# Cross attention: clip left out, mask added beside the layernorm, three rounding buffers; second expert layer: 79 tiles, not 80

**Profiler page.** How to read it: one execution, slowest core, us unless ns; L and a number is a source line. 1 busy time by engine, 2 the same in 40 slices (tenths; PEclk the granted TensorE clock), 3 DMA queues, 4 the chain that set the end, 5 groups by cost and what they waited for, 6 DMA issues and landing times. The chain is left out here.

```text
span 1675.0 us, 19042 instructions
## 1 busy us (share of the span) xinstructions
PE 1355.2 (81%) x5751; PEld 809.5 (48%) x5753; DVE 525.0 (31%) x1366; ACT 406.9 (24%) x691; POOL 663.6 (40%) x621
## 2 busy tenths in 40 slices
PE   0138999599999999990699899789559999999996
PEld 0016676255554555540455577656335555555553
DVE  7885774011111111114410466456301111111110
ACT  3532331011111111111534111223013223323331
POOL 0561477433333333324230343046515445555553
PEclk9967999799999999995699999789869999999998
DMA  9106320189999999964430000753176555555543
GB/s 374 65 0 236 146 85 1 33 311 382 360 386 376 364 378 358 389 212 160 163 141 1 13 1 0 305 120 81 47 173 99 88 99 95 90 91 91 100 73 48
DMA packets 91390, 273.57 MB, mean 163 GB/s; under 512 B 27020, under 2 KB 29836, under 8 KB 77728
## 3 DMA queue, kind: packets, MB, share of 16 engines
q1 hardware_dynamic: 60592, 217.91, 35.1%
q0 software_dynamic: 30720, 54.69, 18.4%
HBM read 224.17 MB, written 52.90 MB: 165 GB/s over the span
## 5 line engine op out<-in xcount | busy, mean ns | idle before, releaser
L1688 PE MATMUL bank<-e_gate_up,x_res 128*128 x640 | 223.5, 493 | 0.8 <-ACT x_res L1734 0.8
L1649 POOL DMA_INDIRECT out<-x_res,e_entries x80 | 126.0, 1575 | 223.9 <-ACT x_res L1746 159.7
L1417 POOL DMA_INDIRECT total<-e_y,e_targets x64 | 91.9, 1435 | 191.5 <-ACT e_y L1513 176.8
L1708 PE MATMUL bank<-e_down,x_res 96*128 x320 | 154.0, 604 | 16.9 <-DMA e_down<-in_down 16.3
L1462 PE MATMUL bank<-e_gate_up,e_xT 128*64 128x352 f32 x1024 | 159.3, 463 | 0.7 <-ACT e_xT L1504 0.7
L505 PE MATMUL bank<-r_xnT,s_gate_up 128*128 128x256 f32 (+2 forms) x640 | 151.5, 396 | 7.3 <-DVE x_res L537 7.3
L1688 PEld LDWEIGHTS bank<-e_gate_up,x_res 128*128 128x128 f32 x640 | 117.0, 193 | 66.6 <-issue 4.3
L505 PEld LDWEIGHTS bank<-r_xnT,s_gate_up 128*128 128x128 f32 (+2 forms) x640 | 114.9, 183 | 39.7 <-issue 12.1
L514 PE MATMUL bank<-s_down,s_hT 128*128 128x512 f32 (+2 forms) x256 | 122.0, 618 | 10.3 <-DVE s_hT L532 10.3
L630 POOL DMA_INDIRECT list<-r_entries,r_slots x96 | 95.0, 989 | 84.3 <-DVE r_entries L853 56.2
L1462 PEld LDWEIGHTS bank<-e_gate_up,e_xT 128*64 128x64 f32 x1024 | 79.3, 138 | 83.1 <-issue 61.2
(11 more groups left out here) (278 smaller groups left out, 1880.7 us busy)
## 6 DMA issues: line engine op xcount, KB each, us to landing
e_gate_up<-in_gate_up SPq DMA_DIRECT2D x64, 1408.0 KB, 9.1
e_down<-in_down SPq DMA_DIRECT2D x32, 1024.0 KB, 12.4
e_down_rest<-in_down_rest SPq DMA_DIRECT2D x32, 384.0 KB, 13.5
e_gate_up<-in_gate_up SPq DMA_DIRECT2D x16, 768.0 KB, 16.6
total<-xa_zeros SPq DMA_DIRECT2D x32, 256.0 KB, 5.4
rows<-r_normed SPq DMA_DIRECT2D x32, 256.0 KB, 3.8
e_down<-in_down SPq DMA_DIRECT2D x16, 384.0 KB, 14.5
x_res<-in_x SPq DMA_DIRECT2D x4, 1024.0 KB, 9.6
```

Of the source, the lines that this page charges most:

```text
L1417: nc.gpsimd.indirect_dma_start(out=dram[f"total0_{e}"], out_offset=bass.IndirectOffsetOnAxis(ap=targets[i][:, e:e + 1], axis=0), in_=y[i][ ...
L1649: nc.gpsimd.indirect_dma_start(out=total, out_offset=bass.IndirectOffsetOnAxis(ap=entries[:, j, 0:1], axis=0), in_=y[j % 2], in_offset=Non ...
L1688: last = nc.tensor.matmul(bank[j % 2][:, 0:2 * W], xT[j % 2][:, k, :], gate_up[:, bass.ds(e * (KC * 2 * W) + k * 2 * W, 2 * W)], start=(k ...
L1708: last = nc.tensor.matmul(bank[6 + j % 2][:], hT[0:w, c, :], down[:, bass.ds(e * (NP * D) + c * D, D)], start=(c == 0), stop=(c == NP - 1))
```

**Timings so far.**

| what | value |
|---|---|
| median of 3 runs | 1671.63 us (1670.79 to 1677.07) |
| profiled execution: time, span | 1676.8 us, 1675.0 us |
| granted TensorE clock, mean | 0.93 |
| PE busy | 1355.2 us (81%) |
| DVE / ACT / POOL busy | 525.0 / 406.9 / 663.6 us |
| stretch 60 to 130 us: DVE, POOL, PE busy | 62.3, 49.9, 22.3 us |
| stretch 1300 to 1600 us: PE busy | 285.3 us |

**Reference program.**

```python
def fp8_quant_dequant(x):                       # over the whole tensor
    scale = 448.0 / max(max(abs(x)), 1e-12)
    q = clip(x * scale, -448.0, 448.0).astype(float8_e4m3fn)
    return q.astype(float32) / scale
def L0_xattn(input, weight, bias):              # per batch: 512x512 @ 512x512
    return einsum('bmk,bkn->bmn', fp8_quant_dequant(input), fp8_quant_dequant(weight)) + bias
def L1_ffn(x):                                  # 2048 tokens, 16 experts, top 4, inner width 192
    scores = sigmoid(x @ router_w.T)
    idx = top_k(scores + e_bias, 4); w = scores[idx] / sum(scores[idx])
    routed = sum over chosen e of w_e * (silu(x @ gate_e.T) * (x @ up_e.T)) @ down_e.T
    return routed + silu(x @ sg.T) * (x @ su.T) @ sd.T
x = x + L0_xattn(layernorm(x), context, mask)   # the mask is the bias
x = x + L0_ffn(layernorm(x))
x = x + L1_xattn(layernorm(x), context, context)
x = x + L1_ffn(layernorm(x))
```

**Change tried.** The clips behind the subtraction go, on both engines. The mask is loaded ahead of the context, and GpSimd adds it to each tile of `x` as soon as the tile is normed, in program order ahead of the all-reduce of the maxima. The buffers `t`, `tb` and `m` become three sets. `N_TILES1` falls from 80 to (8192 + 16 * 127) // 128 = 79, the most tiles that any routing can need; the final waits count odd and even tiles apart.

```diff
-N_TILES1 = T * K1 // P + E1
+N_TILES1 = (T * K1 + E1 * (P - 1)) // P
-        t = sb("t", [P, 2, TB * D])            # tb and m alike
+        t = sb("t", [P, 3, TB * D])
 # sync: x of four batches, then
+                sp.dma_start(mask[:], ...).then_inc(mask_in, 16)
                 ... context of four batches
-                sp.dma_start(mask[:], ...).then_inc(mask_in, 16)
 # gpsimd
+                pool.wait_ge(mask_in, 16)
+                for n in range(NT):
+                    pool.wait_ge(normed, n + 1)
+                    nc.gpsimd.tensor_tensor(x[:, n, :], x[:, n, :], mask[:, n // TB, :], ALU.add).then_inc(masked, 1)
                 pool.wait_ge(row_max, 1)
                 nc.gpsimd.partition_all_reduce(amax[:], amp[:], P, bass.bass_isa.ReduceOp.max).then_inc(all_max, 1)
-                pool.wait_ge(mask_in, 16)
-                pool.wait_ge(normed, NT)
                 for b in range(B):
                     for i, dst in (...):
                         pool.wait_ge(lifted, i + 1)
                         ...
-                        nc.gpsimd.tensor_tensor(dst[:, HALF:], t[:, i % 2, HALF:], m[:, i % 2, HALF:],
-                                                ALU.subtract).then_inc(lowered, 1)
-                        pool.wait_ge(lowered, i + 1)
-                        nc.gpsimd.tensor_scalar(dst[:, HALF:], dst[:, HALF:], FP8_MAX, -FP8_MAX, ALU.min,
-                                                ALU.max).then_inc(quantised_b, 1)
-                    for n in range(TB * b, TB * b + TB):
-                        nc.gpsimd.tensor_tensor(x[:, n, :], x[:, n, :], mask[:, n // TB, :], ALU.add).then_inc(masked, 1)
+                        nc.gpsimd.tensor_tensor(dst[:, HALF:], t[:, i % 3, HALF:], m[:, i % 3, HALF:],
+                                                ALU.subtract).then_inc(quantised_b, 1)
 # scalar, multiply_scale(i, src, s)
-                    if i >= 2:
-                        act.wait_ge(quantised, i - 1)
-                        act.wait_ge(quantised_b, i - 1)
+                    if i >= 3:
+                        act.wait_ge(quantised, i - 2)
+                        act.wait_ge(quantised_b, i - 2)
 # vector, quantise(i, dst): waits alike, then
-                    link(nc.vector.tensor_tensor(dst[:, 0:HALF], t[:, i % 2, 0:HALF], m[:, i % 2, 0:HALF],
-                                                 ALU.subtract))
-                    nc.vector.tensor_scalar(dst[:, 0:HALF], dst[:, 0:HALF], FP8_MAX, -FP8_MAX, ALU.min,
-                                            ALU.max).then_inc(quantised, 1)
+                    nc.vector.tensor_tensor(dst[:, 0:HALF], t[:, i % 3, 0:HALF], m[:, i % 3, 0:HALF],
+                                            ALU.subtract).then_inc(quantised, 1)
 # expert_tiles1, gpsimd
-                    pool.wait_ge(added[i], 8 * n_tiles)
+                    pool.wait_ge(added[i], 16 * ((n_tiles + 1 - i) // 2))
```

More of the change, by code:

```diff
@@ L122, in cross_attention @@
         qxT = sb("qxT", [P, 2, KC, P], BF16)
-        t = sb("t", [P, 2, TB * D])
-        tb = sb("tb", [P, 2, TB * D], BF16)
-        m = sb("m", [P, 2, TB * D], BF16)
+        t = sb("t", [P, 3, TB * D])
+        tb = sb("tb", [P, 3, TB * D], BF16)
+        m = sb("m", [P, 3, TB * D], BF16)
         identb = sb("identb", [P, P], BF16)
@@ L157, in cross_attention @@
         lifted = pg.sem("xa_lifted")
-        lowered = pg.sem("xa_lowered")
         HALF = TB * D * 9 // 16
@@ L179, in _ @@
                                  pg.dram["x"][b].rearrange("(n p) d -> p n d", p=P)).then_inc(x_in[b], 16)
+                sp.dma_start(mask[:], pg.dram["mask"].rearrange("p (b d) -> p b d", b=B)).then_inc(mask_in, 16)
                 for b in range(B):
@@ L182, in _ @@
                                  pg.dram["context"][b].rearrange("(n p) d -> p n d", p=P)).then_inc(c_in[b], 16)
-                sp.dma_start(mask[:], pg.dram["mask"].rearrange("p (b d) -> p b d", b=B)).then_inc(mask_in, 16)
                 for layer in range(2):
@@ L232, in multiply_scale @@
                 def multiply_scale(i, src, s):
-                    if i >= 2:
-                        act.wait_ge(quantised, i - 1)
-                        act.wait_ge(quantised_b, i - 1)
-                    nc.scalar.activation(tb[:, i % 2, :], src, ACT.Copy, scale=s)
-                    nc.scalar.activation(t[:, i % 2, :], src, ACT.Copy, scale=s).then_inc(scaled, 1)
+                    if i >= 3:
+                        act.wait_ge(quantised, i - 2)
+                        act.wait_ge(quantised_b, i - 2)
+                    nc.scalar.activation(tb[:, i % 3, :], src, ACT.Copy, scale=s)
+                    nc.scalar.activation(t[:, i % 3, :], src, ACT.Copy, scale=s).then_inc(scaled, 1)
                 act.wait_ge(scale_ready, 1)
@@ L300, in quantise @@
                     v.wait_ge(scaled, i + 1)
[L301 to L304, removed]
+                    if i >= 3:
+                        v.wait_ge(quantised_b, i - 2)
+                    bits = tb[:, i % 3, :].bitcast(mybir.dt.uint16)
+                    link(nc.vector.tensor_scalar(m[:, i % 3].bitcast(mybir.dt.uint16), bits, EXPONENT_BITS, None,
                                                  ALU.bitwise_and))
-                    link(nc.vector.tensor_scalar(m[:, i % 2], m[:, i % 2], MIN_NORMAL, SNAP, ALU.max, ALU.mult))
-                    nc.vector.tensor_tensor(t[:, i % 2, :], t[:, i % 2, :], m[:, i % 2], ALU.add).then_inc(lifted, 1)
+                    link(nc.vector.tensor_scalar(m[:, i % 3], m[:, i % 3], MIN_NORMAL, SNAP, ALU.max, ALU.mult))
+                    nc.vector.tensor_tensor(t[:, i % 3, :], t[:, i % 3, :], m[:, i % 3], ALU.add).then_inc(lifted, 1)
                     v.wait_ge(lifted, i + 1)
-                    link(nc.vector.tensor_tensor(dst[:, 0:HALF], t[:, i % 2, 0:HALF], m[:, i % 2, 0:HALF],
-                                                 ALU.subtract))
-                    nc.vector.tensor_scalar(dst[:, 0:HALF], dst[:, 0:HALF], FP8_MAX, -FP8_MAX, ALU.min,
-                                            ALU.max).then_inc(quantised, 1)
+                    nc.vector.tensor_tensor(dst[:, 0:HALF], t[:, i % 3, 0:HALF], m[:, i % 3, 0:HALF],
+                                            ALU.subtract).then_inc(quantised, 1)
                 def add(n):
@@ L1644, in add @@
                     for i in range(2 if j >= 2 else 0):
-                        n_before = pool.value_load(pg.tile_after[0:1, i, j:j + 1], min_val=16, max_val=8 * n_tiles)
+                        n_before = pool.value_load(pg.tile_after[0:1, i, j:j + 1], min_val=16, max_val=16 * ((n_tiles + 1) // 2))
                         pool.wait_ge(added[i], n_before)
```

**After the run.** Faster: a run takes 0.97% less time than it did.

| what | before | after |
|---|---|---|
| median of 6 runs each | 1672.57 us | 1656.07 us (1649.46 to 1662.21) |
| ratio after / before, 95% interval | | 0.9903 (0.9876 to 0.993) |
| profiled execution: span | 1675.0 us | 1647.7 us |
| all-reduce of the maxima starts | 44.64 us | 49.54 us |
| last product addition of the cross attention ends | 136.41 us | 124.67 us |

The account below looks back on a forecast made before the run. VectorE was taken to set the cross attention's rounding stage, and TensorE's back-to-back work the tile's cost. 1671.6 - 9 (clip) - 4 (mask and third buffer) - 4.5 (tile) = 1654 us, 1647 to 1662 us in 8 cases of 10.

Parts of the forecast that it names:

- The clip: Cross attention's rounding: removing the 2.02 us clip returns 0.9 us as waiting, so 1.1 us per block, eight blocks about 9 us.
- The mask in the layernorm stretch: Layernorm stretch: mask additions, 2.25 us or less each, nearly fit into GpSimd's idle 43.36 us; no loss expected.
- collision as its way to a slower kernel: Layernorm stretch: mask additions collide with VectorE's statistics and maxima, all-reduce 24 us later, 1678 us; slower by over 0.5%: chance 0.02.
- Mask and third buffer out of the rounding: Cross attention's rounding: mask additions leaving, and a third buffer letting ScalarE scale ahead, together gain 4 us.
- The tile: Second expert layer: one tile fewer, costing 4.96 us on TensorE back to back, takes 4.5 us off.

**Why the prediction was right in the total and wrong in two of its terms.**

The main cause of the gain is the clip. With the clip put back on both engines, and all else as changed, the rounding stretch (from the all-reduce of the maxima to the last product addition of the cross attention) grew from 75.13 to 86.68 us, by 11.55 us, and the kernel took 0.9985 of the time before (0.9969 to 1.0002) instead of 0.9903. The rest of the gain is the tile: the kernel before with 79 tiles alone took 0.9977 (0.996 to 0.9994), 3.8 us less. The moved mask and the third buffer bring next to nothing: with the mask additions put back the kernel took 0.9872 of the time before (0.984 to 0.9905), with two buffers 0.9896 (0.9862 to 0.9931), and both intervals overlap with that of the changed kernel. The cross attention ends 11.7 us earlier, and 11.7 + 3.8 = 15.5 us meet the measured 16 us.

- **The clip, forecast 9 us, measured 11.55.** The step was: the clip's 2.02 us are largely a wait for GpSimd's subtraction, the next block's first operation will wait in its place, so 0.9 us come back in each of eight blocks. The wait is real: with the clip gone, that first operation takes 2.37 us instead of 1.42. With the subtraction wholly on VectorE, it took 0.69 us, and a clip of 2048 columns 0.69 us, where one of 1152 had taken 2.02 beside GpSimd. The 1.1 us left in such a block are 0.3 us of the clip itself and 0.7 us that the first operation had waited for GpSimd's clip. What was mis-sized is the number of blocks. After three of the eight come VectorE's product additions, which read one input from PSUM and keep their 0.70 to 0.75 us beside GpSimd; nothing comes back there, and the clip is worth 2.06 us. Five blocks at 1.1 and three at 2.06 us give 11.7.
- **The mask in the layernorm stretch, forecast no loss, measured 5.42 us.** The step was that GpSimd is idle there, that the additions come batch by batch, and that VectorE reads only one tensor per operation. VectorE's long operations there, the statistics and the maxima, indeed kept their time: four of the statistics 2.46 us beside the mask additions as before. But between them lies a chain of operations on 128 x 4 elements, several with two inputs, which the forecast passed over. The mask came at 17.6 us, so the additions of two batches, 1.22 us each, ran in a row across the chain of batch 2, and five of its operations waited: 0.73 to 1.19 us instead of 0.17. Where the additions kept step with the batches, one operation of batch 3 waited (0.86 us), and nothing behind it. A copy and a multiply-add that read a single tensor waited too, 1.19 us each, so counting inputs was not enough either. With the mask additions put back into the rounding, this chain has 0.17 us an operation, and from the normalising of batch 1 to the all-reduce of the maxima it is 28.02 us instead of 33.44. The forecast had collision as its way to a slower kernel, but pictured it on the wrong operations, the long ones, and as delay of the all-reduce behind GpSimd; GpSimd was done at 41.0 us, 8.5 us before it was needed.
- **Mask and third buffer out of the rounding, forecast 4 us, measured 5.84 us for the mask and none for the buffer.** The step was that the mask additions hold up the next block, and that ScalarE can scale ahead. With the mask additions put back the rounding stretch was 80.97 us against 75.13, with two buffers 74.92. With the loss above, the mask nets 0.4 us in place of 4, no more than two traces of the same code differ by.
- **The tile, forecast 4.5 us, measured 3.8 us** (1.0 to 6.7 by the interval). The step was that one tile costs its own period on TensorE; that period is 4.96 us in both traces.

The two misses, 2.6 us more gained by the clip and 3.6 us less by the mask, nearly cancelled, which is why 1654 us met 1656.07. That they cancelled was luck.

The Trainium skill has the rule behind the waits ("SBUF — State Buffer", section "Who interferes with whom"): VectorE and GpSimd share a pair of ports that one instruction holds to its end; a VectorE operation needs it if it has two inputs in SBUF or runs in a two-port mode, and one with at most one SBUF input outside those modes doesn't contend. The traces agree: beside GpSimd's subtraction the product additions, with one input in PSUM, stay at 0.70 us, a reciprocal of one tensor stays at 0.18 us beside its mask additions, and the 16-bit operation that follows a block takes 2.37 us instead of 0.69. That operation, the copy and the multiply-add read one tensor, so by the rule they ran in a two-port mode; no run here shows the mode itself. The traces agree as well that the first to start keeps the rest waiting: GpSimd's subtraction reads 3.05 us, of which about 1.3 are VectorE's subtraction ahead of it (58.84 + 1.36 = 60.20, against its start at 58.90) and 1.7 its own.

Two things stay open. Where GpSimd does its share of the subtraction, the two engines' clips were only put back together, so what each of them costs is read from the rows and not from a run of its own. And it is not known why the profiled execution of the changed kernel was also quicker in stretches that the change doesn't touch. From the last product addition to the first output scatter, the eight traces range from 1104 to 1116 us without order by kernel.

**What to carry to other kernels.**

A row of VectorE or GpSimd in a trace holds its wait for the other engine, so an operation that reads 2.02 us may need 0.3; look at what stands behind it. If the next operation would wait for the other engine too, it takes over the wait, and only the operation's own time is gained, with what fell away on the other engine (1.1 us of 2.02 here); if it doesn't, as the additions from PSUM here, the whole row is gained (2.06 us). And before work is moved to an idle GpSimd, look for VectorE's tiny operations in that stretch: here most of such a chain waited up to a whole GpSimd instruction each, 5.4 us in all.

**What the runs showed of the hardware that was not expected.**

- An operation of 128 x 4 elements on VectorE takes 0.16 to 0.17 us alone and 1.18 us between back-to-back GpSimd additions of 128 x 512, one addition's length (1.22 us) each time. This holds for a copy and a multiply-add with one input too, but not for a reciprocal (0.18 us).
- Splitting a subtraction 9/16 to 7/16 between VectorE and GpSimd brought nothing: the rounding stretch was 75.13 us split and 73.98 us with all of it on VectorE, one trace each, and two traces of the same cross attention differ by 0.75 us.
